# Attention over the top 128 scores on one core: where three engines do the turned maxima, the verdict's sum and the third tile's tops

## The chip, the cores and the metric

The kernel runs on one core of a Trainium2 chip. The metric is the device time of one execution in microseconds (us); three executions were timed and their median counts. One further execution was recorded by the hardware profiler, and all rows below come from it. Its five engines are called PE (TensorE, matmuls; PEld is its weight load), DVE (VectorE), ACT (ScalarE), POOL (GpSimd) and SP (SyncE, which here only issues DMAs).

## The reference

Two images of 512 channels and 48 x 48 = 2304 positions go through a block: three 1x1 convolutions make q, k and v; attention with 8 heads of 64 channels; a 1x1 convolution with residual; then two 1x1 convolutions (512 to 2048 to 512) with batch norms and a residual. The part that the change touches is the attention, in which each query keeps only its 128 largest scores:

```python
scores = jnp.einsum('bhnd,bhmd->bhnm', q, k) * DHEAD ** (-0.5)
kth = jax.lax.top_k(scores, TOPK)[0][..., -1:]
masked = jnp.where(scores >= kth, scores, jnp.finfo(scores.dtype).min)
attn = jax.nn.softmax(masked, axis=-1)
o = jnp.einsum('bhnm,bhmd->bhnd', attn, v)
```

## The kernel before, in words

The program runs its phases one after the other: `project`, `guess`, `attend`, `output_projection`, `widen`, `narrow`. Only `attend` is changed. It works on 96 units (16 heads of both images, 6 units each); a unit u is 384 queries against all 2304 keys, as three tiles j = 0, 1, 2 of 128 queries.

A unit passes through a pipeline that is four windows long, and every engine runs a function `window(k)` that holds its share of several units in an order written out by hand. The loop runs k from -2 to 98 (12 windows in the loop body, 7 turns, the rest unrolled). Nothing reorders it: each engine takes its instructions in that order and stops at each wait on a semaphore. In window k:

- PE `score(k+1, half)` makes half a tile of scores into `ps_s`, three banks of PSUM which exist once; so each score waits until DVE has kept the one before. Six halves make a unit; halves 0 and 1 of unit k+2 are made at the window's end.
- DVE `keep_half` (L928) copies such a half to `scores` and takes its maximum; `join_maxima` (L935) joins both halves' maxima after half 5.
- POOL `negate_maxima` (L698) negates these; PE `turn_maxima(k-1)` (L798) turns the maxima of three tiles into rows, in spare columns of the same `ps_s` banks, and so waits until `keep_half(k+1, 5)` has read them; ACT `make_shift(k-1)` (L876) copies the rows into `q_cols`; `score(k+2, 0)` waits for that.
- ACT `count_tile(u, r, j)` (L858) counts scores above a trial threshold, in three rounds r; POOL `move_threshold` (L599 to L692) makes the next threshold from the counts of a round's three tiles, and the next round's first count waits for it (`placed`).
- DVE `lower` (L944) hides scores above the third threshold, `largest(j)` (L951) takes the eight largest of each quarter of the rest, `merge` (L962 to L972) makes a sorted list of sixteen of them, `judge` (L981 to L987) picks the 128th score and says whether it is sure.
- PE `tally(k-1)` (L804) sums these verdicts over the partitions, also into `ps_s`; at the next window DVE `take_verdict` (L1082) reads the sum, `settle` repairs the unit if a verdict is missing (rare), and two `mask` (L1099) follow; ACT `mask_last` (L871) masks the third tile.
- PE `turned_scores(k-2, p)` (L768 to L779) makes nine pairs p of key chunks of the masked scores, keys on the partitions, in two banks `ps_t`; ACT `exp_pair` (L865) makes `probs`; PE `weighted(k-2, p)` (L789) sums them with the values. `both(p)` is `weighted(p)` and then `turned_scores(p+2)`.

Short names below: S0 to S5 are the halves of `score`, T0 to T8 the pairs of `turned_scores`, W0 to W8 those of `weighted`, M is `turn_maxima`, a pair of ACT is one `count_tile` and one `exp_pair`, a round is one window in the steady state. From T5 on PE's window runs W4, T6, M, W5, S0, T7, tally, W6, T8, W7, S1, W8. The first line below is what M waits for, the second ACT's order of counts (`make_shift` stands behind the eighth):

```python
pe.wait_ge(kept.sem, upto(kept, min(u + 2, UNITS - 1) if turn is None else u + 2, 2 * UNIT, 2 * UNIT - 1, turn))
tiles = [(k, 1, 0), (k, 1, 1), (k, 1, 2), (k + 1, 0, 0), (k + 1, 0, 1), (k, 2, 0), (k + 1, 0, 2), (k, 2, 1), (k, 2, 2)]
```

Of the kernel before, what the change touches and what calls it, by code (L numbers as in the profile page):

```python
# [48 lines left out]
def wait_apart(eng):  # L49

    eng.nop(nofuse=True)
# [408 lines left out]
def attend(nc, t, first_t, span):  # L460
# [12 lines left out]
    with ctx:  # L473
# [99 lines left out]
        def there(u, turn):  # L573
            return turn is not None or 0 <= u < UNITS

        def upto(st, u, per_unit, n, turn):

            return st.upto(int(u * per_unit + n), turn, int(CYCLE * per_unit))
# [4 lines left out]
        def upto_head(sts, u, turn):  # L583
            h = u // UNITS_PER_HEAD
            return sts[h % 2].upto(h // 2, turn, 1)
# [152 lines left out]
        def _(pe):  # L738
# [43 lines left out]
            def weighted(u, p, turn):  # L782
                head = u // UNITS_PER_HEAD % 2
                if p == 0:
                    pe.wait_ge(vals_loaded[u // UNITS_PER_HEAD % 2].sem, upto_head(vals_loaded, u, turn))
                    pe.wait_ge(out_moved.sem, upto(out_moved, u - 1, 1, 0, turn))
                pe.wait_ge(exped.sem, upto(exped, u, CHUNK_PAIRS, p, turn))
                for c in range(2):
                    last = nc.tensor.matmul(ps_o[0:D + 1, 0:UQ], vals[:, head, 2 * p + c], probs[:, (u * CHUNK_PAIRS + p) % 2, c],  # L789
                                            start=p == 0 and c == 0, stop=p == CHUNK_PAIRS - 1 and c == 1)  # L790
                last.then_inc(summed.sem, 1)
# [14 lines left out]
            def window(k, turn):  # L806
                def both(p):
                    if there(k - 2, turn):
                        weighted(k - 2, p, turn)
                        if p + 2 < CHUNK_PAIRS:  # L810
                            turned_scores(k - 2, p + 2, turn)

                def score_if(u, half):
                    if there(u, turn):
                        score(u, half, turn)

                if there(k - 2, turn):
                    turned_scores(k - 2, 0, turn)
                score_if(k + 1, 2)
                if there(k - 2, turn):  # L820
                    turned_scores(k - 2, 1, turn)
                both(0)
                score_if(k + 1, 3)
                both(1)
                score_if(k + 1, 4)
                both(2)
                score_if(k + 1, 5)
                both(3)
                both(4)
                turn_maxima(k - 1, turn)  # L830
                if there(k - 2, turn):
                    weighted(k - 2, 5, turn)
                score_if(k + 2, 0)
                if there(k - 2, turn):
                    turned_scores(k - 2, 7, turn)
                if there(k - 1, turn):
                    tally(k - 1, turn)
                both(6)
                both(7)
                score_if(k + 2, 1)  # L840
                both(8)
# [3 lines left out]
        @block.scalar  # L845
        def _(act):
            act.sem_inc(exped.sem, exped.open)

            def count_tile(u, r, j, turn):
                if r == 0:  # L850
                    act.wait_ge(kept.sem, upto(kept, u, 2 * UNIT, 2 * j + 1, turn))
                if r == 0 and j == 0:
                    act.wait_ge(turned.sem, upto(turned, u - RING, CHUNK_PAIRS, CHUNK_PAIRS - 1, turn))
                if j == 0:
                    act.wait_ge(placed[r].sem, upto(placed[r], u, 1, 0, turn))
                if r == 0 or j == 0:
                    wait_apart(act)
                nc.scalar.activation(marks[:, u % RING * UNIT + j], kept_scores(u, j), ACT.Sign, bias=now[:, u % RING, j, 0:1], scale=-1.0,  # L858
                                     accum_out=count[:, u % RING, j:j + 1], saturate=False).then_inc(counted[r].sem, 1)

            def exp_pair(u, p, turn):
                act.wait_ge(turned.sem, upto(turned, u, CHUNK_PAIRS, p, turn))
                act.wait_ge(summed.sem, upto(summed, u, CHUNK_PAIRS, p - 2, turn))
                n = (u * CHUNK_PAIRS + p) % 2
                nc.scalar.activation(probs[:, n], ps_t[n][:, :, 0:UQ], ACT.Exp, scale=1.0 / RANGE).then_inc(exped.sem, 1)  # L865

            def mask_last(u, turn):
                act.wait_ge(settled.sem, upto(settled, u, 1, 0, turn))
                act.wait_ge(turned.sem, upto(turned, u - 2, CHUNK_PAIRS, CHUNK_PAIRS - 1, turn))
                wait_apart(act)  # L870
                nc.scalar.activation(steep_marks[:, u % 2], kept_scores(u, NEAR_TILES), ACT.Relu,  # L871
                                     bias=steep_kth[:, u % 2:u % 2 + 1], scale=-STEEP).then_inc(last_masked.sem, 1)

            def make_shift(u, turn):
                act.wait_ge(neg_turned.sem, upto(neg_turned, u, 1, 0, turn))
                nc.scalar.activation(q_cols[D:D + 2, u % 2, 1].rearrange("p (j x) -> p j x", j=UNIT),  # L876
                                     ps_s[0:2, :, UQ:512], ACT.Copy).then_inc(shift_made.sem, 1)

            def move_out(u, turn):
                act.wait_ge(summed.sem, upto(summed, u, CHUNK_PAIRS, CHUNK_PAIRS - 1, turn))  # L880
                act.wait_ge(out_stored.sem, upto(out_stored, u - 1, 1, 0, turn))
                nc.scalar.activation(out_rows[:], ps_o[0:D + 1, 0:UQ], ACT.Copy).then_inc(out_moved.sem, 1)

            def window(k, turn):
                tiles = [(k, 1, 0), (k, 1, 1), (k, 1, 2), (k + 1, 0, 0), (k + 1, 0, 1), (k, 2, 0), (k + 1, 0, 2), (k, 2, 1), (k, 2, 2)]
                for i, (u, r, j) in enumerate(tiles):
                    if there(u, turn):
                        count_tile(u, r, j, turn)
                    if i == 0:
                        if there(k - 3, turn):  # L890
                            exp_pair(k - 3, CHUNK_PAIRS - 1, turn)
                        if there(k - 2, turn):
                            mask_last(k - 2, turn)
                        if there(k - 3, turn):
                            move_out(k - 3, turn)
                    if i == 7 and there(k - 1, turn):
                        make_shift(k - 1, turn)
                    if i and there(k - 2, turn):
                        exp_pair(k - 2, i - 1, turn)

            windows(act, window)

        @block.vector
        def _(dve):
# [197 lines left out]
            def window(k, turn):  # L1102
                new, mid, old = there(k + 1, turn), there(k - 1, turn), there(k - 2, turn)
                if mid:
                    lower(k - 1, 0, turn)
                if old:
                    take_verdict(k - 2, turn)
                if new:
                    keep_half(k + 1, 0, turn)
                if mid:  # L1110
                    largest(0)
                if old:
                    settle(k - 2, turn)
                    nc.vector.tensor_scalar(steep_kth[:, k % 2:k % 2 + 1], kth[:, k % 2, NEAR_TILES:UNIT], STEEP, None, ALU.mult).then_inc(settled.sem, 1)  # L1114
                    for j in range(NEAR_TILES):
                        mask(k - 2, j, turn)
                if new:
                    keep_half(k + 1, 1, turn)
                if mid:
                    lower(k - 1, 1, turn)  # L1120
                if new:
                    keep_half(k + 1, 2, turn)
                if mid:
                    largest(1)
                if new:
                    keep_half(k + 1, 3, turn)
                if mid:
                    lower(k - 1, 2, turn)
                if new:
                    keep_half(k + 1, 4, turn)  # L1130
                if mid:
                    merge((0, 1))
                if new:
                    keep_half(k + 1, 5, turn)
                    join_maxima(k + 1, turn)
                if mid:
                    largest(2)
                    merge((2,))
                    judge(k - 1, turn).then_inc(judged.sem, 1)

            windows(dve, window, lambda turn: own.enter(turn, DVE_RATE), lambda: own.leave(TURNS_B))
# [539 lines left out]
```

## Time and profile before

| | us |
|---|---|
| median of three executions | 4673.46 (4673.35 to 4681.33) |
| the profiled execution | 4674.91 |
| its span, first to last instruction | 4673.2 |
| first and last start of `make_shift` in `attend` | 522.4 and 3596.3 |
| busy: PE, DVE, ACT, POOL | 4114.5, 3565.8, 3193.4, 1345.1 |

The mean granted clock of TensorE over the span is 0.958. A share of busy time is a mean over phases with different limits, and `attend` takes some two thirds of the span. So it is read in the timeline of one steady round, engine by engine, where a bracket at a row's end is the time for which the engine stood idle ahead of that row, and what ended it.

### The profile page before, as it was taken

To read this page: it belongs to the slowest core of one execution; us is meant where nothing else is said; L and a number is where in the kernel's file an instruction comes from. 1 tells how busy PE (TensorE), PEld (TensorE's weight loads), DVE (VectorE), ACT (ScalarE), POOL (GpSimd) and SP (SyncE) were. 2 spreads that over 40 slices of the span, in tenths; PEclk is the share of its full clock that TensorE was granted. 3 is DMA by queue.
4 is the path that set the end of the run, shared out by engine and by line. 5 is a ranking of instruction groups with operands and counts; after the bars stand their busy time and mean duration, and the time that the engine had idled before them with its cause. 6 is when DMAs were issued, how large, how long until landed. Compare 5 with 4: busy or idle time off the path is not lost. (4 is left out here: it accounts for less than half of the span.)

```text
span 4673.2 us, 78661 instructions
## 1 busy us (share of the span) xinstructions
PE 4114.5 (88%) x22836; PEld 3145.9 (67%) x22836; DVE 3565.8 (76%) x6423; ACT 3193.4 (68%) x3382; POOL 1345.1 (29%) x3930
## 2 busy tenths in 40 slices
PE   8997699999979999999677999997999679998996
PEld 7884566666656666666455666665666568887996
DVE  5555799999989999999898999898997443335455
ACT  1221799999979999999687999997997234440002
POOL 0000444434434444444333444443443310000000
PEclk9997699999989999999888999998999889998998
DMA  5442112202112021111101022120110752325335
GB/s 176 158 146 66 43 29 48 46 26 49 30 38 49 25 50 28 46 47 28 41 23 42 26 46 48 28 46 22 46 28 12 204 147 105 112 108 178 94 95 175
DMA packets 253461, 321.54 MB, mean 69 GB/s; under 512 B 105936, under 2 KB 237360, under 8 KB 247792
## 3 DMA queue, kind: packets, MB, share of 16 engines
q1 hardware_dynamic: 241168, 286.83, 21.9%
q0 software_dynamic: 4832, 19.40, 1.3%
q10 hardware_dynamic: 6912, 9.44, 0.6%
q8 instruction: 167, 2.74, 0.3%
q14 instruction: 382, 3.13, 0.2%
HBM read 202.04 MB, written 113.54 MB: 68 GB/s over the span
## 5 line engine op out<-in xcount | busy, mean ns | idle before, releaser
L858 ACT ACTIVATE marks<-scores,now 128x2304 fp8e5<-128x2304 f32 x864 | 1908.1, 2208 | 158.6 <-DVE scores L928 137.9
L789 PE MATMUL ps_o<-probs,vals 128*65 128x384 f32 x3456 | 1262.6, 488 | 9.2 <-ACT probs L865 9.2
L755 PE MATMUL ps_s<-keys,q_rows 128*128 128x384 f32 x3456 | 797.9, 367 | 212.1 <-ACT q_cols L876 105.4
L928 DVE TENSOR_SCALAR_CACHE_REDUCE scores<-ps_s 128x1152 f32<-128x1152 f32 x576 | 777.8, 1350 | 94.8 <-PE ps_s L755 94.1
L755 PEld LDWEIGHTS ps_s<-keys,q_rows 128*128 128x128 f32 x3456 | 606.6, 195 | 329.6 <-ACT q_cols L876 147.4
L768 PE MATMUL ps_t<-q_cols,keys 128*128 128x384 f32 x1728 | 785.8, 455 | 15.2 <-issue 15.2
L951 DVE MAX8 segment_top<-low 128x8 f32<-128x576 f32 x1152 | 788.0, 746 | 0.5
L944 DVE SCALAR_TENSOR_TENSOR low<-marks,scores 128x2304 f32<-128x2304 fp8e5 x288 | 735.8, 2555 | 21.1 <-issue 18.8
L865 ACT ACTIVATE probs<-ps_t 128x768 f32<-128x768 f32 x864 | 688.6, 797 | 29.8 <-PE ps_t L779 27.3
L789 PEld LDWEIGHTS ps_o<-probs,vals 128*65 128x65 f32 x3456 | 435.1, 137 | 351.6 <-issue 322.5
L771 PE MATMUL ps_t<-q_cols,keys_one 66*128 66x384 f32 x1728 | 588.5, 341 | 0.0
L778 PE MATMUL ps_t<-unit,marks 128*128 128x128 fp8e5 x3456 | 393.7, 223 | 153.0 <-DVE marks L1099 153.0
L778 PEld LDWEIGHTS ps_t<-unit,marks 128*128 128x128 fp8e5 x3456 | 234.4, 98 | 304.5 <-issue 304.5
L768 PEld LDWEIGHTS ps_t<-q_cols,keys 128*128 128x128 f32 x1728 | 331.0, 192 | 142.8 <-issue 142.1
L771 PEld LDWEIGHTS ps_t<-q_cols,keys_one 66*128 66x128 f32 x1728 | 330.0, 191 | 88.6
L779 PE MATMUL ps_t<-minus_unit,steep_marks 128*128 128x128 bf16 x1728 | 336.3, 220 | 0.0
L871 ACT ACTIVATE steep_marks<-scores,steep_kth 128x2304 bf16<-128x2304 f32 x96 | 212.9, 2218 | 167.3 <-DVE steep_kth L1114 167.3
L599 POOL TENSOR_SCALAR now<-count 128x3 f32<-128x3 f32 x192 | 39.4, 205 | 998.2 <-ACT marks L858 998.1
L1576 ACT ACTIVATE y<-ebank,bias 128x384 f32 x48 | 23.9, 583 | 395.9 <-PE ebank L1564 395.9
L1433 DVE BATCH_NORM_STATS2 stats<-h 128x6 f32<-128x512 f32 x144 | 96.9, 691 | 253.0 <-ACT h L1408 252.3
L1564 PE MATMUL ebank<-h_hi,w_hi 128*128 128x384 f32 x768 | 258.3, 336 | 22.2 <-DVE h_lo L1602 22.2
L1099 DVE TENSOR_SCALAR marks<-scores,kth 128x2304 fp8e5<-128x2304 f32 x192 | 263.0, 1411 | 0.0
(245 smaller groups left out, 6664.4 us busy)
## 6 DMA issues: line engine op xcount, KB each, us to landing
scratch_h<-h SPq DMA_DIRECT2D x16, 2304.0 KB, 7.6
h_raw<-scratch_h SPq DMA_DIRECT2D x192, 192.0 KB, 2.4
q_rows<-scratch_q_hi SPq DMA_DIRECT2D x192, 96.0 KB, 2.4
q_rows<-scratch_q_lo SPq DMA_DIRECT2D x192, 96.0 KB, 2.5
q_cols<-scratch_q_hi SPq DMA_DIRECT2D x192, 96.0 KB, 2.4
x_raw<-in_x POOLq DMA_DIRECT2D x12, 768.0 KB, 5.4
scratch_q_hi<-part_hi SPq DMA_DIRECT2D x48, 192.0 KB, 1.9
scratch_q_lo<-part_lo SPq DMA_DIRECT2D x48, 192.0 KB, 1.9
```

The costliest lines, as they stand in the source:

```text
L755: last = nc.tensor.matmul(ps_s[:, c, 0:UQ], q_rows[:, u % 2, part, j * P:(j + 1) * P], keys[:, u // UNITS_PER_HEAD % 2, (h * 3 + c) * UQ:( ...
L768: nc.tensor.matmul(bank[:, c, 0:UQ], keys[:, head, chunks[c]], q_cols[:, u % 2, 0], start=True, stop=False)
L771: nc.tensor.matmul(bank[:, c, 0:UQ], keys_one[:, head, chunks[c]], q_cols[0:D + 2, u % 2, 1], start=False, stop=False)
L778: nc.tensor.matmul(bank[:, c, j * P:(j + 1) * P], marks[:, u % RING * UNIT + j, chunks[c]], unit8[:], start=False, stop=False)
L779: last = nc.tensor.matmul(bank[:, c, NEAR_TILES * P:UQ], steep_marks[:, u % 2, chunks[c]], minus_unit[:], start=False, stop=True)
L789: last = nc.tensor.matmul(ps_o[0:D + 1, 0:UQ], vals[:, head, 2 * p + c], probs[:, (u * CHUNK_PAIRS + p) % 2, c], start=p == 0 and c == 0, ...
L858: nc.scalar.activation(marks[:, u % RING * UNIT + j], kept_scores(u, j), ACT.Sign, bias=now[:, u % RING, j, 0:1], scale=-1.0, accum_out=co ...
L865: nc.scalar.activation(probs[:, n], ps_t[n][:, :, 0:UQ], ACT.Exp, scale=1.0 / RANGE).then_inc(exped.sem, 1)
L928: nc.vector.tensor_scalar(kept_scores(u, j)[:, h * (N // 2):(h + 1) * (N // 2)].rearrange("p (c x) -> p c x", c=3), ps_s[:, :, 0:UQ], 1.0, ...
L944: nc.vector.scalar_tensor_tensor(low[:], marks[:, u % RING * UNIT + j], 0.0, kept_scores(u, j), ALU.min, ALU.add).then_inc(own.sem, own.one())
L951: last = nc.vector.max(segment_top[:, j, s], low[:, s * SEGMENT:(s + 1) * SEGMENT])
L1099: nc.vector.tensor_scalar(marks[:, u % RING * UNIT + j], kept_scores(u, j), kth[:, u % 2, j:j + 1], MASKED, ALU.is_lt, ALU.mult, saturate= ...
```

## The change

Four places in `attend` get another order; no instruction is added or taken away in the steady state (on DVE the merges stand together, so their waits are grouped anew). On PE, M goes ahead of T6, and W5 goes behind S0. On ACT, the count `(k, 2, 1)` goes ahead of `(k+1, 0, 2)`, and `make_shift` goes ahead of that one, behind `exp_pair` 5. On DVE, `largest(2)` goes ahead of the last `keep_half`, and all merges go behind it.

```diff
                 both(3)
-                both(4)
+                if there(k - 2, turn):
+                    weighted(k - 2, 4, turn)
                 turn_maxima(k - 1, turn)
                 if there(k - 2, turn):
-                    weighted(k - 2, 5, turn)
+                    turned_scores(k - 2, 6, turn)
                 score_if(k + 2, 0)
-                if there(k - 2, turn):
-                    turned_scores(k - 2, 7, turn)
+                both(5)
                 if there(k - 1, turn):
                     tally(k - 1, turn)
```
```diff
-                tiles = [(k, 1, 0), (k, 1, 1), (k, 1, 2), (k + 1, 0, 0), (k + 1, 0, 1), (k, 2, 0), (k + 1, 0, 2), (k, 2, 1), (k, 2, 2)]
+                tiles = [(k, 1, 0), (k, 1, 1), (k, 1, 2), (k + 1, 0, 0), (k + 1, 0, 1), (k, 2, 0), (k, 2, 1), (k + 1, 0, 2), (k, 2, 2)]
...
-                    if i == 7 and there(k - 1, turn):
-                        make_shift(k - 1, turn)
                     if i and there(k - 2, turn):
                         exp_pair(k - 2, i - 1, turn)
+                    if i == 6 and there(k - 1, turn):
+                        make_shift(k - 1, turn)
```
```diff
                 if mid:
-                    merge((0, 1))
+                    largest(2)
                 if new:
                     keep_half(k + 1, 5, turn)
                     join_maxima(k + 1, turn)
                 if mid:
-                    largest(2)
-                    merge((2,))
+                    merge((0, 1, 2))
                     judge(k - 1, turn).then_inc(judged.sem, 1)
```

PE, the middle of a window, before: W4 (L789), the ten matmuls of T6, M (L798), W5, S0 (L755).

```order
L789 MATMUL ps_o<-probs,vals 65x384 x2
L768 MATMUL ps_t<-q_cols,keys 128x384
L771 MATMUL ps_t<-q_cols,keys_one 128x384
L768 MATMUL ps_t<-q_cols,keys 128x384
L771 MATMUL ps_t<-q_cols,keys_one 128x384
L778 MATMUL ps_t<-unit,marks 128x128 x2
L779 MATMUL ps_t<-minus_unit,steep_marks 128x128
L778 MATMUL ps_t<-unit,marks 128x128 x2
L779 MATMUL ps_t<-minus_unit,steep_marks 128x128
L798 MATMUL ps_s<-round_unit,neg_max 2x128 x3
L789 MATMUL ps_o<-probs,vals 65x384 x2
L755 MATMUL ps_s<-keys,q_rows 128x384 x6
```

The same place of PE with the change:

```order
L789 MATMUL ps_o<-probs,vals 65x384 x2
L798 MATMUL ps_s<-round_unit,neg_max 2x128 x3
L768 MATMUL ps_t<-q_cols,keys 128x384
L771 MATMUL ps_t<-q_cols,keys_one 128x384
L768 MATMUL ps_t<-q_cols,keys 128x384
L771 MATMUL ps_t<-q_cols,keys_one 128x384
L778 MATMUL ps_t<-unit,marks 128x128 x2
L779 MATMUL ps_t<-minus_unit,steep_marks 128x128
L778 MATMUL ps_t<-unit,marks 128x128 x2
L779 MATMUL ps_t<-minus_unit,steep_marks 128x128
L755 MATMUL ps_s<-keys,q_rows 128x384 x6
L789 MATMUL ps_o<-probs,vals 65x384 x2
```

M stands one T earlier, and between M and S0 there is now T6 in place of W5.

ACT, the end of a window, before; `scores0` to `scores2` are tiles j = 0 to 2. The counts are (k, 2, 0), (k+1, 0, 2), (k, 2, 1), (k, 2, 2) and then (k+1, 1, 0), the next window's first.

```order
L858 ACTIVATE marks,count<-scores0,now 128x2304
L865 ACTIVATE probs<-ps_t0 128x768
L858 ACTIVATE marks,count<-scores2,now 128x2304
L865 ACTIVATE probs<-ps_t1 128x768
L858 ACTIVATE marks,count<-scores1,now 128x2304
L876 ACTIVATE q_cols<-ps_s 2x384
L865 ACTIVATE probs<-ps_t0 128x768
L858 ACTIVATE marks,count<-scores2,now 128x2304
L865 ACTIVATE probs<-ps_t1 128x768
L858 ACTIVATE marks,count<-scores0,now 128x2304
```

The same place of ACT with the change; the counts are (k, 2, 0), (k, 2, 1), (k+1, 0, 2), (k, 2, 2), (k+1, 1, 0):

```order
L858 ACTIVATE marks,count<-scores0,now 128x2304
L865 ACTIVATE probs<-ps_t0 128x768
L858 ACTIVATE marks,count<-scores1,now 128x2304
L865 ACTIVATE probs<-ps_t1 128x768
L876 ACTIVATE q_cols<-ps_s 2x384
L858 ACTIVATE marks,count<-scores2,now 128x2304
L865 ACTIVATE probs<-ps_t0 128x768
L858 ACTIVATE marks,count<-scores2,now 128x2304
L865 ACTIVATE probs<-ps_t1 128x768
L858 ACTIVATE marks,count<-scores0,now 128x2304
```

`make_shift` no longer stands behind the count of round 0 (k+1, 0, 2); and between that count and the first of round 1, (k+1, 1, 0), there is one count now where there were two.

DVE, the end of a window, before: the fifth `keep_half`, the merges of tiles 0 and 1, the sixth `keep_half`, `largest(2)` (L951), the merge of tile 2.

```order
L928 TENSOR_SCALAR scores,half_max<-ps_s 128x1152
L962 MAX best<-segment_top 128x8 x2
L967 MATCH_REPLACE rest<-best,segment_top 128x32 x2
L972 MAX best<-rest 128x8 x2
L928 TENSOR_SCALAR scores,half_max<-ps_s 128x1152
L935 TENSOR_TENSOR row_max<-half_max 128x3
L951 MAX segment_top<-low 128x8 x4
L962 MAX best<-segment_top 128x8
L967 MATCH_REPLACE rest<-best,segment_top 128x32
L972 MAX best<-rest 128x8
```

The same place of DVE with the change:

```order
L928 TENSOR_SCALAR scores,half_max<-ps_s 128x1152
L951 MAX segment_top<-low 128x8 x4
L928 TENSOR_SCALAR scores,half_max<-ps_s 128x1152
L935 TENSOR_TENSOR row_max<-half_max 128x3
L962 MAX best<-segment_top 128x8 x3
L967 MATCH_REPLACE rest<-best,segment_top 128x32 x3
L972 MAX best<-rest 128x8 x3
```

What stands between the last two `keep_half` is now `largest(2)`, and the merges of three tiles run together behind.

## Rows read from the trace of the kernel before

**Rows 1.** The page's part 1: busy time and share of the span, by engine.
```profile
PE 4114.5 (88%) x22836; PEld 3145.9 (67%) x22836; DVE 3565.8 (76%) x6423; ACT 3193.4 (68%) x3382; POOL 1345.1 (29%) x3930
```
**Rows 2.** The view of one line, `make_shift`: count, duration min/median/max, first and last start.
```profile
L876 ACT ACTIVATE q_cols<-ps_s x96: 477/477/478, 522.4 to 3596.3; 2x384 fp32r<-2x384 f32 x96
```
**Rows 3.** Busy time by stretch: PE, PEld, DVE, ACT, POOL, then clock and DMA.
```profile
2014.48:2045.32 30.84, 28.78 (x167) 20.21 (x167) 28.80 (x51) 29.44 (x30) 14.23 (x41) 1.00 0.10 28
```
**Rows 4.** Timeline of ACT (start, duration, what; idle before and releaser), one round.
```profile
2009.26 2.22 ACT L858 ACTIVATE marks<-scores,now 128x2304 fp8e5<-128x2304 f32 x1 [0.68 <-DVE scores L928]
...
2012.16 2.20 ACT L858 ACTIVATE marks<-scores,now 128x2304 fp8e5<-128x2304 f32 x1
...
2014.48 0.48 ACT L876 ACTIVATE q_cols<-ps_s 2x384 fp32r<-2x384 f32 x1
...
2015.69 2.20 ACT L858 ACTIVATE marks<-scores,now 128x2304 fp8e5<-128x2304 f32 x1
...
2018.58 2.21 ACT L858 ACTIVATE marks<-scores,now 128x2304 fp8e5<-128x2304 f32 x1
...
2021.95 2.22 ACT L871 ACTIVATE steep_marks<-scores,steep_kth 128x2304 bf16<-128x2304 f32 x1 [0.37 <-DVE steep_kth L1114]
...
2024.45 2.21 ACT L858 ACTIVATE marks<-scores,now 128x2304 fp8e5<-128x2304 f32 x1
...
2033.53 2.22 ACT L858 ACTIVATE marks<-scores,now 128x2304 fp8e5<-128x2304 f32 x1 [0.30 <-DVE scores L928]
...
2040.10 2.22 ACT L858 ACTIVATE marks<-scores,now 128x2304 fp8e5<-128x2304 f32 x1 [0.67 <-DVE scores L928]
```
**Rows 5.** Timeline of DVE, the same round.
```profile
2006.25 0.28 DVE L962 MAX8 best<-segment_top 128x8 f32<-128x32 f32 x2
...
2007.80 1.36 DVE L928 TENSOR_SCALAR_CACHE_REDUCE scores<-ps_s 128x1152 f32<-128x1152 f32 x1 [0.48 <-PE ps_s L755]
...
2009.36 2.74 DVE L951 MAX8 segment_top<-low 128x8 f32<-128x576 f32 x4
...
2014.06 2.56 DVE L944 SCALAR_TENSOR_TENSOR low<-marks,scores 128x2304 f32<-128x2304 fp8e5 x1
2017.55 0.15 DVE L1082 TENSOR_REDUCE all_verdict<-ps_s 1x3 int32<-1x6 f32 x1 [0.94 <-PE ps_s L804]
...
2035.81 1.35 DVE L928 TENSOR_SCALAR_CACHE_REDUCE scores<-ps_s 128x1152 f32<-128x1152 f32 x1
...
2038.63 1.36 DVE L928 TENSOR_SCALAR_CACHE_REDUCE scores<-ps_s 128x1152 f32<-128x1152 f32 x1 [0.47 <-PE ps_s L755]
```
**Rows 6.** Timeline of PE, the same round: M, S0, tally, W0.
```profile
2012.27 0.37 PE L798 MATMUL ps_s<-round_unit,neg_max 128*2 128x128 f32 x3
...
2015.01 1.33 PE L755 MATMUL ps_s<-keys,q_rows 128*128 128x384 f32 x6 [1.08 <-ACT q_cols L876]
...
2017.32 0.19 PE L804 MATMUL ps_s<-verdict,one_each 128*1 128x6 f32 x2
...
2028.04 1.46 PE L789 MATMUL ps_o<-probs,vals 128*65 128x384 f32 x4
```
**Rows 7.** Timeline of PE, the round's end: W4, then the first matmul of T6.
```profile
2040.79 1.46 PE L789 MATMUL ps_o<-probs,vals 128*65 128x384 f32 x4
2041.79 0.63 PE L768 MATMUL ps_t<-q_cols,keys 128*128 128x384 f32 x1
```
**Rows 8.** Timeline of POOL, the same round: steps of `move_threshold`.
```profile
2014.79 1.88 POOL L612 TENSOR_TENSOR part<-ends,width 128x3 f32<-128x3 f32 x1
...
2029.80 0.20 POOL L599 TENSOR_SCALAR now<-count 128x3 f32<-128x3 f32 x1 [6.59 <-ACT marks L858]
...
2032.86 0.19 POOL L612 TENSOR_TENSOR part<-ends,width 128x3 f32<-128x3 f32 x1
...
2033.53 2.42 POOL L692 TENSOR_TENSOR now<-ends,part 128x3 f32<-128x3 f32 x1
...
2042.56 0.20 POOL L599 TENSOR_SCALAR now<-count 128x3 f32<-128x3 f32 x1 [1.39 <-ACT marks L858]
```

## Prediction, made before the changed kernel ran

> **What bounds the kernel now.** I read the shares by engine first. PE is busy for 88% of the span, DVE 76%, ACT 68% [rows 1]; as a mean over six phases that names no bound. So I went to the line of `make_shift`, which runs once a unit: 96 times between 522.4 and 3596.3 us [rows 2], 32.36 us a round on average. A steady round is 30.83 us (the sixth `keep_half` starts at 2007.80 and again at 2038.63 [rows 5]); the difference, 95 x 1.53 = 145 us, lies in the rounds with a repair or a turn of the loop, which the change does not touch. In one steady round PE, DVE and ACT are busy for 28.78, 28.80 and 29.44 us of 30.84 at a granted clock of 1.00 [rows 3], the full level of 2.4 GHz. Three engines within 0.7 us of each other, and none full: the bound is a loop of waits through all three.
>
> The timelines show it as a closed ring, start to start. `keep_half` 5 at 2007.80 [rows 5] frees the ACT count (k+1, 0, 2) at 2009.26, 1.46 later, which waited for it (idle 0.68). Behind that count stand (k, 2, 1) at 2012.16, 2.90 later, and `make_shift` at 2014.48, 2.32 later [rows 4]. S0 starts at 2015.01, 0.53 later, after 1.08 idle on PE; the tally at 2017.32, 2.31 later [rows 6]. DVE, idle for 0.94, takes the verdict at 2017.55, 0.23 later, works without a stop to the fifth `keep_half` at 2035.81, 18.26 later, and reaches the sixth at 2038.63, 2.82 later, of which 0.47 is waiting for S5 [rows 5]. The sum is 1.46 + 2.90 + 2.32 + 0.53 + 2.31 + 0.23 + 18.26 + 2.82 = 30.83, the whole round. The reader should see two detours in it: `make_shift` stands behind a count that itself needs the last `keep_half`, and DVE's `largest(2)` (2.74) stands outside the ring while DVE idles inside it.
>
> **The change, part by part.**
>
> *ACT.* The count (k, 2, 1) needs nothing from this window's `keep_half`, so it goes first and `make_shift` follows it; the count (k+1, 0, 2) comes behind. The wait of 0.67 [rows 4] for the last `keep_half` goes, as ACT arrives there a pair and `make_shift` later. In the ring, 1.46 + 2.90 + 2.32 is replaced by keep, M and `make_shift` alone.
>
> *DVE.* `largest(2)` now fills the time in which DVE waited 0.48 for S5 and ran 1.07 of merges (2006.25 to 2007.32 [rows 5]); the sixth `keep_half` comes about 2.7 - 1.55 = 1.2 later than now, and finds S5 done. The merges of all three tiles run behind it. One tile's merge and the judgement took 1.96 (from 2009.36 + 2.74 to 2014.06 [rows 5]). With all three tiles no row shows it: at least 1.96 if two tiles hide in the waits of the third, at most 1.96 + 1.07 = 3.03. I take 2.4, nearer the low end, as two tiles together needed 1.07 and one alone some 1.0.
>
> *PE.* M moves ahead of T6, T6 fills the time until `make_shift` is done, and W5 goes behind S0. The idle 1.08 before S0 [rows 6] is covered by T6. M now makes T6 wait if `keep_half` 5 is late; W5 puts 1.00 (2040.79 to 2041.79 [rows 7]) between S0 and the tally, and T7 behind a W may cost up to 0.3 more: S0 to tally 3.3 to 3.6, I take 3.5. POOL and SP keep their orders; SP's waits stay on the same events.
>
> *The ring after the change.* From `make_shift`: 0.53 to S0, 3.5 to the tally, 0.23 to the verdict, 18.26 to the fifth `keep_half`, 1.3 for it, 2.7 for `largest(2)`, 1.4 for the sixth, then M 0.37 [rows 6] with two hand-overs of 0.1: 28.5. DVE's own work is 30.83 - 0.48 - 0.94 = 29.4 less what the joint merges save, PE's 28.8. So none of these sets the new round.
>
> *What is late next.* ACT's own work. A pair is 2.89 (2015.69 to 2018.58), nine are 26.01; `mask_last` and the output's move 2.50 (2021.95 to 2024.45); `make_shift` 0.64 (2012.16 to 2015.69 less a pair) [rows 4]: 29.15. Its waits ahead of `mask_last` and (k+1, 0, 1), 0.37 and 0.30 [rows 4], go, since DVE is no longer behind it. But one wait is new. The first count of the next window, (k+1, 1, 0), needs the threshold that POOL makes from the count (k+1, 0, 2). Before, three pairs and `make_shift` lay from the one to the other, 9.32 (2009.26 to 2018.58 [rows 4]). Now it is two pairs, 5.78. POOL begins 2.46 after that count's start (2040.10 [rows 4] to 2042.56 [rows 8]), needs 3.73 to its last step (2029.80 to 2033.53) and 0.2 for it (a step not held up takes 0.19) [rows 8], and 0.1 to ACT (2009.16 to 2009.26): 6.48. So ACT waits 0.70, with no room below that as long as its order stands, and the round is 29.15 + 0.70 = 29.85 at the least.
>
> *POOL behind DVE.* The same step L612 took 0.19 at 2032.86 and 1.88 at 2014.79, where it ended with DVE's `lower` (2014.06 + 2.56 = 2016.62); L692 took 2.42 in the same way [rows 5, 8]. So `lower` holds POOL up. Where does `lower(0)` fall now? The ring's parts up to the sixth `keep_half`, with its join (1.56) and 2.4 for merges and judgement, put its start 30.5 after `make_shift`, that is 0.6 after the next one, and its end 3.2 after it. POOL's first step would start 0.5 + 2.46 = 2.96 after it. It meets the last 0.2. A longer round pulls `lower(0)` earlier against ACT, so half of that counts; with the spread of the terms I take 0.05: 29.9, a gain of 0.93 a round. The Trainium skill ("SBUF — State Buffer", section "Who interferes with whom") speaks against this change: a DVE instruction with two SBUF inputs and a POOL instruction that reads SBUF exclude each other, and whichever issues second is blocked to the other's end. By that rule the trace agrees (1.88 against 0.19), and if `lower(0)` began after POOL had, the round would be 31.5; this is the second rival.
>
> **The sum.** 95 rounds x 0.93 = 88 us, less 6 where the pipeline fills and drains (rounds there are not bound by the ring; an estimate of one pair of 2.89 at each end): 82. Against the profiled execution's 4674.9 that is 4593; the median stood 1.4 below that execution, so 4592. The lower end: all 95 rounds at 29.85 and nothing lost, 4675 - 93 - 1 = 4581, rounded out to 4577 for the terms' spread of 0.05 a round.
>
> **The rivals.**
>
> *PE sets the stretch to `make_shift`.* After `exp_pair` 0 PE runs without a stop from W0 to M: 13.75 (2028.04 [rows 6] to 2041.79 [rows 7], T6 left out). With the exponential (2.89 - 2.20 = 0.7, and 0.1 to its end), M 0.37 and the hand-overs this is 15.0. ACT needs 0.7 + 5 x 2.89 = 15.15 for the same stretch. The cover is 0.15. M behind a W is not in the trace; up to 0.3 more than now (as for T7), and each hand-over or `keep_half` 0.2 later comes on top: a round of 30.3 to 30.4. For it: the small cover; against: the 1.4 of slack in the ring. Time: 4675 - 95 x 0.45 + 6 - 1 = 4637.
>
> *Slower: `lower(0)` falls on the whole threshold chain.* If POOL's first step gets ahead and `lower(0)` then starts, a later step is held as L612 was, 1.69 more: 29.15 + 0.70 + 1.69 = 31.54, 0.71 longer than now, 4675 + 67 - 1 = 4741. It decides when `lower(0)` starts more than 2.96 after `make_shift`, 2.4 later than worked out. For it: it happens to that chain in every round now, where three pairs hide it. Against: it would take 2.4 us of unknown DVE or PE waits, and a longer round moves `lower(0)` away from the chain.
>
> *No change.* M now stands ahead of T6 and `keep_half` 5 comes 1.2 later; if M waits for it, T6, S0 and the tally come late together and the ring keeps its length: 4673. Against: M's place on PE (after W4) is no earlier than the new `keep_half`'s end by more than some tenths.
>
> **How the numbers follow.** The likeliest case, the threshold wait, gets 0.68; PE's stretch 0.15; no change 0.07; slower 0.10. A measurement of this kernel can tell 0.2%, 9 us, from nothing. Faster by more than that: 0.68 + 0.15 = 0.83; within it 0.07; slower 0.10. The range from 4577 to 4648 holds the first two cases with their bounds (the second reaches 30.45 a round); the other 0.17 is left out.
>
> **What would show it.** Right: steady `make_shift` to `make_shift` near 29.9; ACT idle some 0.7 before each window's first count, ended by POOL's threshold; no wait of ACT for the sixth `keep_half`; PE's idle before S0 gone; DVE still waiting for the tally, by more than 0.94. PE's stretch: ACT idle before `make_shift`, ended by M. Slower: L612 or another step of the chain at 1 us or more ahead of that first count. Wrong in any case: a round above 30.5 without one of these waits, or a granted clock below 1.00 in steady rounds.

## The result, and the profile after

The changed kernel's median is 4639.30 us (4634.74 to 4644.01, four runs), that of before beside it 4675.33 (4673.35 to 4681.33). The ratio is 0.9921, 95% interval 0.9908 to 0.9933: 36 us or 0.8% faster. The forecast was 4592, 82 us faster; the direction was right, the size less than half of it.

The views answer to those of before. First the page's part 1 and the line of `make_shift` (count, duration min/median/max, first and last start), to be held against [rows 1, 2].

```profile
span 4633.0 us, 78565 instructions
...
PE 4122.8 (89%) x22836; PEld 3146.3 (68%) x22836; DVE 3542.2 (76%) x6423; ACT 3175.7 (69%) x3382; POOL 1550.2 (33%) x3930
```
```profile
L876 ACT ACTIVATE q_cols<-ps_s x96: 478/479/482, 520.3 to 3556.1; 2x384 fp32r<-2x384 f32 x96
```

The span fell from 4673.2 by 40.2 us, and from the first to the last `make_shift` it fell by 38.1 (3073.9 to 3035.8); so the gain lies in `attend`, as meant. POOL, with the same instructions, is busy for 1550 us where it was 1345: nothing was added to it, some of its steps got longer. The total is no price, though. Most of the 205 us lies in steps that no other engine is seen to wait for; the line that turns out to matter, L599, takes 78.8 us in all where it took 39.4.

Two successive rounds show where. Busy time by stretch, from one `make_shift` to the next (PE, PEld, DVE, ACT, POOL, then clock and DMA; before in [rows 3]):

```profile
1991.78:2022.03 30.25, 28.88 (x168) 20.22 (x168) 28.39 (x49) 29.23 (x30) 16.21 (x40) 1.00 0.10 29
2022.03:2052.59 30.56, 28.77 (x168) 20.20 (x168) 28.81 (x52) 29.25 (x31) 16.14 (x40) 1.00 0.48 104
```

These two rounds are 30.25 and 30.56 us, where a round was 30.84 and was forecast at 29.9. Over the rounds without a repair or a turn of the loop (82 of them in each trace, from the starts of `make_shift`) the mean went from 30.83 to 30.38. ACT's timeline of these rounds, [rows 4] before:

```profile
1991.78 0.48 ACT L876 ACTIVATE q_cols<-ps_s 2x384 fp32r<-2x384 f32 x1
1992.28 2.22 ACT L858 ACTIVATE marks<-scores,now 128x2304 fp8e5<-128x2304 f32 x1
...
1995.19 2.20 ACT L858 ACTIVATE marks<-scores,now 128x2304 fp8e5<-128x2304 f32 x1
...
1999.13 2.22 ACT L858 ACTIVATE marks<-scores,now 128x2304 fp8e5<-128x2304 f32 x1 [0.95 <-POOL now L692]
...
2022.03 0.48 ACT L876 ACTIVATE q_cols<-ps_s 2x384 fp32r<-2x384 f32 x1
2022.54 2.22 ACT L858 ACTIVATE marks<-scores,now 128x2304 fp8e5<-128x2304 f32 x1
...
2025.44 2.21 ACT L858 ACTIVATE marks<-scores,now 128x2304 fp8e5<-128x2304 f32 x1
...
2029.69 2.22 ACT L858 ACTIVATE marks<-scores,now 128x2304 fp8e5<-128x2304 f32 x1 [1.26 <-POOL now L692]
```

The old waits are gone: the one for the last `keep_half` (0.67), the one ahead of `mask_last` and the one ahead of (k+1, 0, 1). One wait is left in a round, ahead of each window's first count, and POOL's threshold ends it. Reckoned from the time at which ACT was free (a pair of 2.89 after 1995.19 and 2025.44), it is 1.05 and 1.36 us. POOL in the same rounds, [rows 8] before:

```profile
1994.75 0.57 POOL L599 TENSOR_SCALAR now<-count 128x3 f32<-128x3 f32 x1 [3.53 <-ACT marks L858]
...
1998.85 0.20 POOL L692 TENSOR_TENSOR now<-ends,part 128x3 f32<-128x3 f32 x1
...
2025.01 0.88 POOL L599 TENSOR_SCALAR now<-count 128x3 f32<-128x3 f32 x1 [3.53 <-ACT marks L858]
...
2029.40 0.20 POOL L692 TENSOR_TENSOR now<-ends,part 128x3 f32<-128x3 f32 x1
```

The first step of the threshold chain takes 0.57 and 0.88 us in place of 0.20; over the 82 rounds it is 0.67 on average. DVE and PE say why ([rows 5, 6] before):

```profile
1992.70 2.56 DVE L944 SCALAR_TENSOR_TENSOR low<-marks,scores 128x2304 f32<-128x2304 fp8e5 x1
1996.47 0.15 DVE L1082 TENSOR_REDUCE all_verdict<-ps_s 1x3 int32<-1x6 f32 x1 [1.21 <-PE ps_s L804]
...
2011.28 1.36 DVE L928 TENSOR_SCALAR_CACHE_REDUCE scores<-ps_s 128x1152 f32<-128x1152 f32 x1 [0.19 <-PE ps_s L755]
...
2015.04 1.35 DVE L928 TENSOR_SCALAR_CACHE_REDUCE scores<-ps_s 128x1152 f32<-128x1152 f32 x1
...
2018.96 1.34 DVE L928 TENSOR_SCALAR_CACHE_REDUCE scores<-ps_s 128x1152 f32<-128x1152 f32 x1
...
2021.12 0.09 DVE L967 MATCH_VALUE_LOAD rest<-best,segment_top 128x8 f32 x1 [0.23 <-DVE best L962]
...
2023.27 2.56 DVE L944 SCALAR_TENSOR_TENSOR low<-marks,scores 128x2304 f32<-128x2304 fp8e5 x1
```
```profile
1991.11 0.64 PE L798 MATMUL ps_s<-round_unit,neg_max 128*2 128x128 f32 x3
...
1992.66 1.30 PE L755 MATMUL ps_s<-keys,q_rows 128*128 128x384 f32 x6
...
1996.24 0.19 PE L804 MATMUL ps_s<-verdict,one_each 128*1 128x6 f32 x2
...
2007.57 1.51 PE L789 MATMUL ps_o<-probs,vals 128*65 128x384 f32 x4 [0.44 <-ACT probs L865]
```

`lower(0)` ends at 1992.70 + 2.56 = 1995.26 and at 2025.83; POOL's held step ends 0.06 behind it, at 1995.32 and 2025.89. It is the same hold, in the same chain, as that of 1.88 at L612 before [rows 8]. There three pairs of ACT hid it; now there are two, and nothing hides it.

### The profile page after: what moved, and what is told of

The parts are those of the page before. It is cut to its first block and busy times, and to the rows that moved or that the text cites. A ratio compares the mean times of both kernels' runs of the same rounds, so it can differ in the third digit from the quotient of the medians.

```text
span 4633.0 us, 78565 instructions
## 1 busy us (share of the span) xinstructions
PE 4122.8 (89%) x22836; PEld 3146.3 (68%) x22836; DVE 3542.2 (76%) x6423; ACT 3175.7 (69%) x3382; POOL 1550.2 (33%) x3930
## 5 line engine op out<-in xcount | busy, mean ns | idle before, releaser
L789 PE MATMUL ps_o<-probs,vals 128*65 128x384 f32 x3456 | 1276.7, 492 | 155.7 <-ACT probs L865 155.4
L755 PE MATMUL ps_s<-keys,q_rows 128*128 128x384 f32 x3456 | 798.0, 367 | 52.5 <-DVE scores L928 31.6
L789 PEld LDWEIGHTS ps_o<-probs,vals 128*65 128x65 f32 x3456 | 436.0, 137 | 541.1 <-issue 327.6
L951 DVE MAX8 segment_top<-low 128x8 f32<-128x576 f32 x1152 | 787.5, 746 | 0.4
L755 PEld LDWEIGHTS ps_s<-keys,q_rows 128*128 128x128 f32 x3456 | 609.0, 195 | 96.8 <-issue 41.3
L599 POOL TENSOR_SCALAR now<-count 128x3 f32<-128x3 f32 x192 | 78.8, 411 | 779.2 <-ACT marks L858 779.1
```

The costliest lines, as they stand in the source:

```text
L755: last = nc.tensor.matmul(ps_s[:, c, 0:UQ], q_rows[:, u % 2, part, j * P:(j + 1) * P], keys[:, u // UNITS_PER_HEAD % 2, (h * 3 + c) * UQ:( ...
L951: last = nc.vector.max(segment_top[:, j, s], low[:, s * SEGMENT:(s + 1) * SEGMENT])
```

## The experiments

The trace alone does not tell whether ACT's wait sets the round, or is what some other bound leaves over. Two theories: **H**, `lower(0)` holds POOL's threshold chain, ACT waits for that chain and the round grows by each bit of the hold; **R**, PE's stretch up to M or the ring through tally and verdict sets the round, and the wait is slack. All runs start from the changed kernel. Each ratio is against the kernel before, run beside it.

**1. The hold taken away.** DVE judges a unit behind the next unit's `lower(0)`:

```diff
                 if mid:
                     lower(k - 1, 0, turn)
                 if old:
+                    judge(k - 2, turn).then_inc(judged.sem, 1)
                     take_verdict(k - 2, turn)
...
                     merge((0, 1, 2))
-                    judge(k - 1, turn).then_inc(judged.sem, 1)
```

> The changed kernel, but DVE judges a unit behind the next unit's lower(0) instead of ahead of it; so lower(0) starts and ends some 0.9 us earlier against ACT. Theory H (lower(0) holds up the first step of POOL's threshold chain by 0.35 to 0.66 us, and ACT waits for that chain once a round): the hold goes, the first step L599 falls back to 0.2 us, ACT's wait for the threshold falls from 1.05 - 1.36 to 0.7, a round from 30.43 on average to 29.9 - 30.0, some 4639 - 45 = 4594 us. Theory R (PE's stretch up to turn_maxima, or the ring through tally and verdict, sets the round, and ACT's wait is only what is left over): nothing changes, 4639 within 9.

Measured: 4598.95 us, ratio 0.984 (0.9824 to 0.9857), 40 us below the changed kernel; the mean round is 29.91. DVE, POOL and ACT in one round:

```profile
2001.88 2.56 DVE L944 SCALAR_TENSOR_TENSOR low<-marks,scores 128x2304 f32<-128x2304 fp8e5 x1
```
```profile
2004.51 0.20 POOL L599 TENSOR_SCALAR now<-count 128x3 f32<-128x3 f32 x1 [3.44 <-ACT marks L858]
...
2008.22 0.20 POOL L692 TENSOR_TENSOR now<-ends,part 128x3 f32<-128x3 f32 x1
```
```profile
2002.04 2.22 ACT L858 ACTIVATE marks<-scores,now 128x2304 fp8e5<-128x2304 f32 x1
...
2008.51 2.22 ACT L858 ACTIVATE marks<-scores,now 128x2304 fp8e5<-128x2304 f32 x1 [0.57 <-POOL now L692]
```

`lower(0)` ends at 2004.44, 0.07 ahead of POOL's first step, which is back at 0.20. From count to count it is 2008.51 - 2002.04 = 6.47, against the 6.48 that the prediction worked out. R fails here. This version beats both kernels.

**2. The hold made longer.** Four idle MAX8 on DVE ahead of each `lower(0)`, in front of a wait in which DVE stands idle anyway:

```diff
                 if mid:
+                    if old:
+                        for s in range(4):
+                            nc.vector.max(spare_top[:, s], unit[:])
                     lower(k - 1, 0, turn)
```

> The changed kernel with four idle MAX8 on DVE (128 columns each, into a spare tile, together some 0.6 to 0.8 us) ahead of each lower(0). DVE stands idle for 0.9 to 1.2 us before the verdict right behind lower(0), so on DVE's own path the added work is covered. Theory H: lower(0) ends 0.6 to 0.8 later, POOL's first step is held for that much longer, each round grows by 0.6 to 0.8, 4700 to 4715 us. Theory R: covered, 4639 within 9.

Measured: 4700.62 us, ratio 1.006 (1.0044 to 1.0077), 61 us above the changed kernel and slower than the kernel before. DVE (where L1108 are the four), POOL and ACT of one round:

```profile
2026.09 0.86 DVE L1108 MAX8 spare_top<-unit 128x8 f32<-128x128 f32 x4
2026.87 2.54 DVE L945 SCALAR_TENSOR_TENSOR low<-marks,scores 128x2304 f32<-128x2304 fp8e5 x1
2029.65 0.15 DVE L1083 TENSOR_REDUCE all_verdict<-ps_s 1x3 int32<-1x6 f32 x1 [0.23 <-PE ps_s L805]
```
```profile
2027.92 1.54 POOL L600 TENSOR_SCALAR now<-count 128x3 f32<-128x3 f32 x1 [3.53 <-ACT marks L859]
```
```profile
2033.28 2.22 ACT L859 ACTIVATE marks<-scores,now 128x2304 fp8e5<-128x2304 f32 x1 [1.93 <-POOL now L693]
```

The added work delays `lower(0)` by 0.78 (2026.09 to 2026.87). DVE itself stays covered: it still waits for the tally. Yet the mean round grew from 30.38 to 31.13, by 0.75, nearly the whole delay. Averaged over the rounds, ACT's idle time ahead of the window's first count grew by 0.64 of that (1.07 to 1.71); most of the rest is idle time of ACT for PE in some rounds. The round shown is one of the longer ones; in most, POOL's first step takes 1.23 to 1.27. (In this kernel the line numbers are one higher.)

**3. A longer chain without a hold.** On top of run 1, one idle step in POOL's chain:

```diff
                 next_threshold(nc.gpsimd, pool, a, workplaces[0], invert)
+                if r == 0:
+                    nc.gpsimd.tensor_tensor(idle_step[:], minus_one[:], minus_one[:], ALU.mult)
+                    pool.drain()
```

> The kernel with the judgement behind lower(0), and one idle POOL step with its drain (0.35 us start to start) in the threshold chain of the first round. It tells whether ACT's remaining wait of 0.57 to 0.67 us for the threshold sets the round or is what another bound leaves over. Theory H: every round grows by 0.35, from 29.87 to 30.22, some 4599 + 33 = 4632 us. Rival (PE's stretch or the ring sets the round of 29.87): at most 0.1 a round, 4599 to 4609 us.

Measured: 4624.87 us, ratio 0.9889 (0.9872 to 0.9905); the mean round went from 29.91 to 30.25, by 0.34 of the 0.35 added. ACT's idle time ahead of the window's first count (L862 in this kernel) shows it, 0.57 in run 1:

```profile
2052.39 2.22 ACT L862 ACTIVATE marks<-scores,now 128x2304 fp8e5<-128x2304 f32 x1 [0.89 <-POOL now L696]
```

So even the wait that is left in run 1 is the bound. The time grew by 26 us where 33 was expected; the profiled executions' stretch from the first to the last `make_shift` grew by 28, which is 82 rounds of 0.34, where the 33 reckoned with 95.

**4. ACT's counts in the old order**, PE and DVE as changed:

```diff
-                tiles = [(k, 1, 0), (k, 1, 1), (k, 1, 2), (k + 1, 0, 0), (k + 1, 0, 1), (k, 2, 0), (k, 2, 1), (k + 1, 0, 2), (k, 2, 2)]
+                tiles = [(k, 1, 0), (k, 1, 1), (k, 1, 2), (k + 1, 0, 0), (k + 1, 0, 1), (k, 2, 0), (k + 1, 0, 2), (k, 2, 1), (k, 2, 2)]
```

> The changed kernel with ACT's counts in the old order, (k+1,0,2) ahead of (k,2,1); make_shift stays behind exp_pair 5. Both theories: no threshold wait (three pairs lie between again), but make_shift stands behind a count that waits for the last keep_half, which now comes behind largest(2); ACT idles 1.3 to 1.9 us for it and the ring is 31.0 to 31.3 long, 4695 to 4720 us: slower than before the change. If it is faster than the changed kernel, the threshold wait was the whole price of the swap and the ring is shorter than worked out.

Measured: 4697.36 us, ratio 1.0046 (1.0029 to 1.0063), the mean round 31.08. ACT:

```profile
2020.34 2.22 ACT L858 ACTIVATE marks<-scores,now 128x2304 fp8e5<-128x2304 f32 x1 [1.77 <-DVE scores L928]
2023.37 0.48 ACT L876 ACTIVATE q_cols<-ps_s 2x384 fp32r<-2x384 f32 x1
```

The threshold wait is gone, and 1.77 us for the last `keep_half` stand ahead of the count that `make_shift` is behind. The swap of the counts pays a wait at the threshold for a larger one there.

**5. PE in the old order** (M behind T6, W5 ahead of S0), ACT and DVE as changed:

```diff
-                if there(k - 2, turn):
-                    weighted(k - 2, 4, turn)
+                both(4)
                 turn_maxima(k - 1, turn)
                 if there(k - 2, turn):
-                    turned_scores(k - 2, 6, turn)
+                    weighted(k - 2, 5, turn)
                 score_if(k + 2, 0)
-                both(5)
+                if there(k - 2, turn):
+                    turned_scores(k - 2, 7, turn)
```

> The changed kernel with PE's old order (turn_maxima behind T6, W5 ahead of S0). Theory H: turn_maxima ends 1.0 to 1.1 later, ACT waits some 1.0 for it ahead of make_shift, and as POOL's chain then starts that much later against lower(0), its hold goes: 29.2 + 1.0 + 0.7 = 30.9 a round, some 4685 us, no faster than before the change by more than noise. Theory R with PE's stretch as the bound: the whole 1.05 is added to 30.43, 31.5 a round, some 4740 us.

Measured: 4689.94 us, ratio 1.0032 (1.0021 to 1.0044), the mean round 30.96. ACT, then POOL:

```profile
2019.66 0.48 ACT L876 ACTIVATE q_cols<-ps_s 2x384 fp32r<-2x384 f32 x1 [1.10 <-PE ps_s L798]
2026.64 2.22 ACT L858 ACTIVATE marks<-scores,now 128x2304 fp8e5<-128x2304 f32 x1 [0.58 <-POOL now L692]
```
```profile
2022.63 0.20 POOL L599 TENSOR_SCALAR now<-count 128x3 f32<-128x3 f32 x1 [4.59 <-ACT marks L858]
```

H has it right in its odd detail too: M costs ACT 1.10, but as the chain then starts later against `lower(0)`, the hold is gone (0.20), and the threshold wait is the smallest again. The round grows by 0.58, not by 1.1.

**6. DVE in the old order** (merges of tiles 0 and 1, the last `keep_half`, `largest(2)`, the merge of tile 2), ACT and PE as changed:

```diff
                 if mid:
-                    largest(2)
+                    merge((0, 1))
                 if new:
                     keep_half(k + 1, 5, turn)
                     join_maxima(k + 1, turn)
                 if mid:
-                    merge((0, 1, 2))
+                    largest(2)
+                    merge((2,))
```

> The changed kernel with DVE's old order (merges of tiles 0 and 1 ahead of the last keep_half, largest(2) and the merge of tile 2 behind it); ACT and PE as changed. lower(0) starts 6.26 us after the last keep_half in place of 3.99, while that keep_half comes 1.1 earlier, so lower(0) falls 1.2 later against make_shift. Theory H: it holds POOL's first step 1.2 to 1.4 longer, ACT waits 2.3 to 2.7 for the threshold, a round is 31.6 to 31.8, some 4750 to 4765 us, far slower than before the change. Theory R (PE and ACT set the round, DVE has 0.9 to 1.2 to spare): at most 0.3 a round, 4639 to 4668 us.

Measured: 4787.76 us, ratio 1.0248 (1.0229 to 1.0267): 148 us slower than the changed kernel, the mean round 32.13. DVE, POOL and ACT:

```profile
2006.26 2.56 DVE L944 SCALAR_TENSOR_TENSOR low<-marks,scores 128x2304 f32<-128x2304 fp8e5 x1
```
```profile
2006.79 2.08 POOL L599 TENSOR_SCALAR now<-count 128x3 f32<-128x3 f32 x1 [4.26 <-ACT marks L858]
```
```profile
2012.67 2.22 ACT L858 ACTIVATE marks<-scores,now 128x2304 fp8e5<-128x2304 f32 x1 [2.45 <-POOL now L692]
```

The step is held for most of `lower(0)`, and ACT waits 2.45, as H had it. But the time is 23 us above H's range. The rounds of 31.7 fit H; many others are near 32.5, and in those ACT has a second wait, for PE, ahead of `move_out` (L882) or of `make_shift`. One of them, from 2035.56 to 2068.07, shows both:

```profile
2049.71 0.49 ACT L882 ACTIVATE out_rows<-ps_o 65x384 f32<-65x384 f32 x1 [0.18 <-PE ps_o L789]
...
2068.07 0.48 ACT L876 ACTIVATE q_cols<-ps_s 2x384 fp32r<-2x384 f32 x1 [0.50 <-PE ps_s L798]
```

Over the rounds these two come to some 0.3 on average. H had no term for them, and what delays PE there was not tried.

## Why the prediction was right in direction and wrong in size

- **The old ring and its two detours: right.** The waits that were to go went; each of the three parts undone alone (runs 4 to 6) makes the kernel slower than before the change.
- **The time fell inside the stated range, by luck.** 4639 lies between 4577 and 4648, and 2 us from the 4637 given for the rival "PE sets the stretch". That rival is not what happened: in the rounds shown ACT's idle time was ended by POOL's threshold, not by M.
- **"What is late next": right.** ACT's own work was put at 29.15; the rounds of 30.25 and 30.56 less their waits of 1.05 and 1.36 give 29.20. The threshold wait was put at 0.70 for an unhindered chain; run 1, where nothing hinders it, has a round of 29.9 and 6.47 from count to count.
- **"POOL behind DVE": wrong, and this is the step that failed.** `lower(0)` was put at 0.6 after `make_shift` with its end at 3.2; it starts 0.92 and 1.24 after it (1992.70 - 1991.78, 2023.27 - 2022.03) and ends at 3.5 and 3.8. The term was taken as 0.05 us a round (half of the 0.2 of overlap would have been 0.1) and measures 0.47, the step's average of 0.67 less its own 0.20. With it the round adds up: 29.20 + 0.70 + 0.47 = 30.37, against 30.38. Run 1, which takes the hold away, gives 40 us back.
- **What made `lower(0)` late**, part by part from one `make_shift` at 1991.78: to S0 0.88 in place of 0.53, as S0 now stands behind T6, which is not done when `make_shift` is; S0 to tally 3.58 in place of 3.5; verdict to the fifth `keep_half` 18.57 in place of 18.26, with a wait for PE of 0.19 in it; the fifth to the last 3.92 in place of 4.0; the last `keep_half` to `lower(0)` 4.31 in place of 3.96, with the pause of 0.23 at L967 in it. Together `lower(0)` comes 1.0 later after that `make_shift`, and as the round is 0.35 longer than forecast, 0.65 later after the next one: 1.24 in place of 0.6. The first is a plain slip: the prediction said that T6 covers the wait, and did not ask when T6 ends.
- **"A longer round pulls `lower(0)` earlier, so half of that counts": wrong.** It holds only while DVE waits for nothing that ACT delays. In the trace after, DVE waits within the round for PE's score (0.19 at 2011.28). Run 2 shows the outcome: 0.78 of delay, 0.75 of round. That this score is late because ACT's late exponentials delay PE (W0 waits 0.44 for one at 2007.57, where it did not wait before) was not tried by itself, but the traces agree: DVE's wait for it is 0.32 on average here, 0.20 in run 3 and 0.02 in run 1, as ACT's wait for the threshold goes from 1.07 to 0.94 and 0.62.
- **The ends: right in size.** 95 rounds of 0.45 (30.83 less 30.38) come to 43; the measured 38 from the first to the last `make_shift` leaves about 5 lost, against 6 taken. Where it is lost was not as forecast: at the start the first `make_shift` comes 2.1 us earlier, and at the end the last two rounds take 54.9 us in place of 48.9.
- **The rival on the slower side was real**: the same mechanism at 0.5 in place of 1.69 us. The held step ends 0.05 to 0.06 us behind `lower` at 0.57, 0.88, 1.54 and 2.08 us of length. The rule of the Trainium skill ("SBUF — State Buffer", "Who interferes with whom"), that the one of the two that issues second is blocked to the other's end, agrees with these rows for POOL behind DVE; no run here shows the reverse. The prediction had a case for a hold of 0.05 and one for 1.69, and none for what lies between. Yet once the step is held, each further delay of `lower(0)` against it lengthens the hold by as much, and the terms of its place added up to 30.5 with a spread of some tenths each. The prediction should have carried that spread into the round, and not a mean of 0.05.
- PE's stretch did not bind, but only just: M ends 0.03 ahead of `make_shift` (1991.11 + 0.64 against 1991.78), and in 7 steady rounds ACT waits 0.1 for it. Of the case "no change" nothing shows: the last `keep_half` ahead of that M ended at 1990.05, 1.06 before M starts.

## What to carry to other kernels

When a change removes slack between two engines in a closed ring, write down for each hand-over that got shorter what can lengthen it, and price it at the far end of where the disturbing instruction may fall, not at its mean place. A wait for a chain of small steps on one engine can be set by what another engine runs beside that chain: moving 0.9 us of DVE instructions behind the disturbing one was worth 40 us here, more than the whole change before it. And when something is said to be covered by other work, check when that work ends as well as when it starts.

## What the runs showed of the hardware

- A step of POOL on a 128x3 tile, 0.20 us by itself, ends 0.05 to 0.06 us after the `SCALAR_TENSOR_TENSOR` of DVE (two inputs in SBUF, 2.56 us) that was running when it started, with 0.5 to 2.0 us of that left: 2025.01 + 0.88 against 2023.27 + 2.56, 2006.79 + 2.08 against 2006.26 + 2.56.
- M behind W4 took 0.64 us, against 0.37 behind T6 [rows 6].
- Most rounds are near 30.25, 30.55 or 30.64. Just ahead of the longer one shown, DVE paused 0.23 us at L967 within its own merges, which put `lower(0)` that much later. Such a pause, of 0.2 to 0.3, stands ahead of 19 of the steady rounds; POOL's first step takes 0.93 on average behind it, and 0.58 elsewhere. What makes the pause is open. The share of DMA does not tell: around the merges (2020.51 to 2022.30) it was 0.48, and 0.52 around those without a pause (1990.26 to 1991.70).
